# A graph layer and a mixture of experts on one core: other banks for the experts' products in the last part, and a later place for one transpose

## The chip, the cores and the metric

One core of one Trainium2 chip runs the program. The metric is device time in microseconds (us) of one execution; lower is better. The engines are named as in the profile: PE is TensorE (matmuls), PEld its weight loads, DVE is VectorE, ACT is ScalarE, POOL is GpSimd, SP is SyncE, which issues most of the DMAs. Each engine works through its own list of instructions in order; semaphores tie the lists together.

## What is computed

`x` has 6250 rows (nodes) of 256 values. A graph layer over 200000 edges is added to it, then a mixture of eight experts:

```python
x = x + gnn(layernorm(x), node_vec1, src, dst, edge_attr_4, edge_attr_8, ...)
tokens = layernorm(x)
probs = softmax(tokens @ router_w.T)          # 8 experts
rw, re = top_k(probs, 2); rw = rw / rw.sum()
combine[n, re[n]] = rw[n]                     # (N, 8), two nonzero in a row
out = tokens
for e in range(8):
    h = gelu(tokens @ w1[e] + b1[e])          # 256 -> 256
    out = out + combine[:, e:e+1] * (h @ w2[e] + b2[e])
x = x + out
```

Every expert is computed for every row, and `combine` weights its result.

## The kernel before, in words

**Tiling.** The edges are cut into `NG` groups, four groups to a block. The nodes are cut into 25 chunks of `CT = 2` tiles of 128 rows; the last chunk, `LASTC`, has one tile. While a block's edges are gathered (POOL, L776), multiplied (DVE) and summed by node (PE, L656 and L658), the chunks before it go through the experts. `unrolled(step)` writes these steps out one after another. When the last group is through, what is left of the experts has no edge work beside it: experts 5 (its second product) to 7 of chunk c-2, all eight of chunk c-1, all eight of chunk c, with c = `LASTC`. This is the last part, and its order is written out by hand for each engine (PE from L1064, ACT from L880, DVE from L1264).

**One expert.** For expert e of a chunk:

- `up` on PE (L522 to L524, `up_mms`): tokens times w1, twelve matmuls of 256 columns (128 in the last chunk) into the bank `h_ps`, a half of the tensor `pair`. It waits for `gelu_done` of expert e-1, which has read that bank.
- `gelu` on ACT (L570, `gelus`): two activations from `h_ps` to `g_s[e % 2]`, after this `up` and after the `down` of expert e-2, which has read that buffer.
- `down` on PE (L565, `down_mms`): eight matmuls (four in the last chunk) from `g_s` and w2 into the bank `e_ps`. It waits for the gelu of e and for `acc_done` of expert e-1, which has read that bank.
- `take` on DVE (L639, `accumulate`): the rows plus the weight `comb` times `e_ps`, one instruction a tile.

On PE, `up(e)` stands ahead of `down(e-1)`, so that the gelu runs beside a product.

**Once a chunk.** `to_yT` (L479) and `to_o` (L487, L491) finish the graph layer, `residual` and `norm` (DVE, L574 to L592) make the tokens, `turn` (L498) transposes them, `take_tnT` (ACT, L831) copies them, `split` and `upper` (DVE L555, L557, ACT L560) cut them in two parts, `route` (L504) gives the logits, `shift` (DVE, L596, L598), `power` (ACT, L818) and `router` (DVE, L613 to L632, some twenty small instructions in a row) give `comb`. `turn_comb` (PE, L509) transposes `comb` into `misc`, the other half of `pair`; `take_combT` (ACT, L842) copies it; `to_bias` (PE, L514) multiplies it by b2; `add_bias` (DVE, L635) adds that. All these products go into the one bank `misc`.

**Banks.** PSUM has eight banks of 2 KB a partition, all of them in use: `w_ps` (two tensors of two banks each, read by the edge work on DVE), `y_ps` (sums by node, copied by `take_part`, L810), `pair` (two) and `e_ps`. In the last part nothing of the edge work uses `w_ps`, and `y_ps` is read for the last time by the `take_part` at its start.

PE's list for the stretch around the change (c is `LASTC`):

```python
down(c - 1, 0)
route(c, c % 2)
up(c - 1, (c - 1) % 2, 2)
down(c - 1, 1)
pe.wait_ge(shifted, c + 1)
turn_comb(c - 1, (c - 1) % 2)
up(c - 1, (c - 1) % 2, 3)
to_bias(c - 1)
down(c - 1, 2)
pe.wait_ge(bias_added, c)
turn_comb(c, c % 2)
for e in range(4, NE):
    up(c - 1, (c - 1) % 2, e)
    down(c - 1, e - 1)
```

DVE's list there is `take(c-1, 0)`, `shift(c)`, `split(c)`, `take(c-1, 1)`, `add_bias(c-1)`, `router(c)`, `take(c-1, 2)` and on.

Of the kernel before, what the change touches and what calls it, by code (L numbers as in the profile page):

```python
# [11 lines left out]
ALU = mybir.AluOpType  # L12
# [3 lines left out]
P = 128  # L16
# [9 lines left out]
NG = -(-E // GROUP)  # L26
# [71 lines left out]
def gnn_moe(nc, x, z, zt, src, dst, dst_nat, firsts, bases, sh, e8, wlin, wsc, fc0, fc1, w_l20, w_l21,  # L98
# [5 lines left out]
    with ExitStack() as whole:  # L104
# [279 lines left out]
        with ExitStack() as c2:  # L384
# [45 lines left out]
            e_ps = c2.enter_context(nc.psum_tensor("e_ps", [P, CT, D], F32))  # L430

# [25 lines left out]
            def tiles_of(c):  # L457
                return NT - CT * LASTC if isinstance(c, int) and c == LASTC else CT
# [58 lines left out]
            def up_mms(pe, c, k, e, tiles):  # L517
                n = tiles * P
                for m in range(2):
                    for b in range(2):  # L520
                        w_high, w_low = w1_hi[:, e, b, m * P:(m + 1) * P], w1_lo[:, e, b, m * P:(m + 1) * P]
                        pe.matmul(h_ps[:, m, 0:n], w_high, t_hi[k][:, b, 0:n], start=(b == 0), stop=False)  # L522
                        pe.matmul(h_ps[:, m, 0:n], w_high, t_lo[k][:, b, 0:n], start=False, stop=False)  # L523
                        last = pe.matmul(h_ps[:, m, 0:n], w_low, t_hi[k][:, b, 0:n], start=False, stop=(b == 1))  # L524
                last.then_inc(up_mm, 1)
# [36 lines left out]
            def down_mms(pe, c, e, tiles):  # L562
                for t in range(tiles):
                    for m in range(2):
                        last = pe.matmul(e_ps[:, t, :], g_s[e % 2][:, m, t * P:(t + 1) * P], w2_s[:, e, m, :], start=(m == 0), stop=(m == 1))  # L565
                last.then_inc(down_mm, 1)

            def gelus(act, c, e, tiles):
                for m in range(2):
                    last = act.activation(g_s[e % 2][:, m, 0:tiles * P], h_ps[:, m, 0:tiles * P], ACT.Gelu, bias=b1_s[:, e, m:m + 1])  # L570
                last.then_inc(gelu_done, 1)
# [65 lines left out]
            def accumulate(dve, c, k, e, xb, tiles):  # L637
                for t in range(tiles):
                    last = dve.scalar_tensor_tensor(xb[:, t, :], e_ps[:, t, :], comb[k][:, t, e:e + 1], xb[:, t, :], ALU.mult, ALU.add)  # L639
                last.then_inc(acc_done, 1)  # L640
# [29 lines left out]
            with nc.Block() as block:  # L670
# [126 lines left out]
                def _(act):  # L797
                    bad = act.value_load(flag[0:1, 0:1], min_val=0, max_val=1)
                    with act.If(bad == 0):
# [44 lines left out]
                        def gelu(c, e):  # L844
# [38 lines left out]
                        gelu(c - 2, 6)  # L883
# [3 lines left out]
                        gelu(c - 2, 7)  # L887
                        take_yT(c, 1)
                        gelu(c - 1, 0)
                        deviation(c)  # L890
                        power(c - 1)
                        gelu(c - 1, 1)
                        take_tnT(c, c % 2)
                        gelu(c - 1, 2)
# [3 lines left out]
                        gelu(c - 1, 3)  # L898
                        take_combT(c)
                        for e in range(4, NE):  # L900
                            gelu(c - 1, e)
                        for e in range(NE):
                            gelu(c, e)
                    with act.Else():
                        store_xnT(act)
                        for e in range(NE):
                            round_w1(act, e)
                        with act.Fori(0, NGP * GT) as s:
                            act.wait_ge(g_hid, s + 1)
                            act.activation(hid[0][0:RN, 0, 0:P], misc[0:RN, 0:P], ACT.Silu, scale=HID_SCALE).then_inc(g_silu, 1)  # L910
                        with act.Fori(0, NC) as c:
                            for half in range(2):
                                act.wait_ge(yT_mm, 2 * c + half + 1)
                                act.copy(yT[:, 2 * half:2 * half + 2, :], misc[:, :].rearrange("p (k n) -> p k n", k=2)).then_inc(yT_taken, 1)
                            act.wait_ge(var2, c + 1)
                            act.activation(std2[:, :], mv2[:, :, 1], ACT.Sqrt, bias=eps_col[:, 0:1]).then_inc(std_done, 1)
                            act.wait_ge(tnT_mm, c + 1)
                            act.copy(tnT[:, :, :], misc[:, :].rearrange("p (k n) -> p k n", k=2)).then_inc(tnT_taken, 1)
                            act.wait_ge(t_masked, c + 1)
                            round_t(act, c, 0, CW)  # L920
                            act.wait_ge(shifted, c + 1)
                            act.activation(prob[:, :, :], rest[:, :, :], ACT.Exp).then_inc(powered, 1)
                            act.wait_ge(combT_mm, c + 1)
                            act.copy(combT[:, :], misc[0:NE, 0:CW]).then_inc(combT_taken, 1)
                            for e in range(NE):
                                act.wait_ge(up_mm, NE * c + e + 1)
                                gelus(act, c, e, CT)

                @block.tensor
                def _(pe):  # L930
                    bad = pe.value_load(flag[0:1, 0:1], min_val=0, max_val=1)
                    with pe.If(bad == 0):
# [56 lines left out]
                        def up(c, k, e):  # L989
# [9 lines left out]
                        def down(c, e):  # L999
# [66 lines left out]
                        down(c - 2, 5)  # L1066
                        up(c - 2, c % 2, 6)
# [4 lines left out]
                        down(c - 2, 6)  # L1072
                        up(c - 2, c % 2, 7)
                        pe.wait_ge(yT_taken, 2 * c + 1)
                        to_yT(c, c % 2, 1)
                        down(c - 2, 7)
                        up(c - 1, (c - 1) % 2, 0)
# [3 lines left out]
                        up(c - 1, (c - 1) % 2, 1)  # L1081
                        pe.wait_ge(shifted, c)
                        turn(c)
                        down(c - 1, 0)
                        route(c, c % 2)
                        up(c - 1, (c - 1) % 2, 2)
                        down(c - 1, 1)
                        pe.wait_ge(shifted, c + 1)
                        turn_comb(c - 1, (c - 1) % 2)
                        up(c - 1, (c - 1) % 2, 3)  # L1090
# [7 lines left out]
                        up(c, c % 2, 0)  # L1098
                        down(c - 1, NE - 1)
                        for e in range(1, NE):  # L1100
                            up(c, c % 2, e)
                            down(c, e - 1)
                            if e == 2:
                                to_bias(c)
                        down(c, NE - 1)
                    with pe.Else():
# [14 lines left out]
                        with pe.Fori(0, NC) as c:  # L1121
# [18 lines left out]
                            for e in range(NE):  # L1140
                                up_mms(pe, c, 0, e, CT)
                                pe.wait_ge(gelu_done, NE * c + e + 1)
                                down_mms(pe, c, e, CT)
                                pe.wait_ge(acc_done, NE * c + e + 1)
# [3 lines left out]
                def _(dve):  # L1148
                    bad = dve.value_load(flag[0:1, 0:1], min_val=0, max_val=1)
                    with dve.If(bad == 0):  # L1150
# [68 lines left out]
                        def take(c, k, e):  # L1219
# [8 lines left out]
                            accumulate(dve, c, k, e, x_tile(c, k), tiles_of(c))  # L1228
# [38 lines left out]
                        take(c - 2, c % 2, 5)  # L1267
                        split(c - 1, (c - 1) % 2)
                        take(c - 2, c % 2, 6)
                        take(c - 2, c % 2, 7)  # L1270
# [4 lines left out]
                        take(c - 1, (c - 1) % 2, 0)  # L1275
                        shift(c)
                        split(c, c % 2)
                        take(c - 1, (c - 1) % 2, 1)
                        add_bias(c - 1, (c - 1) % 2)
                        router(c, c % 2)  # L1280
                        for e in range(2, NE):
                            take(c - 1, (c - 1) % 2, e)
                        take(c, c % 2, 0)
                        take(c, c % 2, 1)
                        add_bias(c, c % 2)
                        for e in range(2, NE):
                            take(c, c % 2, e)
                    with dve.Else():
# [27 lines left out]
                        with dve.Fori(0, NC) as c:  # L1316
# [18 lines left out]
                            for e in range(NE):  # L1335
# [3 lines left out]
                                accumulate(dve, c, 0, e, X[0], CT)  # L1339
# [75 lines left out]
```

## Time and profile before

| what | value |
|---|---|
| median of 3 runs | 2148.12 us (2147.89 to 2148.21) |
| the profiled execution | 2148.71 us, of it 2146.9 us from the first instruction to the last (the span) |
| PE busy | 1996.2 us, 93% of the span |
| DVE busy | 1718.1 us, 80% |
| POOL busy | 1521.0 us, 71% |
| ACT busy | 739.1 us, 34% |
| mean granted clock of TensorE | 0.974 of full speed |

Times in rows count from the start of the span. Busy time of PE is not time at its peak, since matmuls overlap: the start of the next row tells more than the end of one. The last part runs from about 2071 us to the last instruction on a compute engine at 2141.65 us; the last store and its wait end the span.

### The profile page before, as it was taken

The numbers are of one execution on the slowest core, as the hardware profiler recorded it, in microseconds if no ns is written. First come the engines' busy times: TensorE is split into PE (matmuls) and PEld (weight loads), VectorE is DVE, ScalarE is ACT, GpSimd is POOL, SyncE is SP. The second block draws the span as 40 slices with busy tenths as digits, with TensorE's granted clock in tenths as the row PEclk, the third lists the DMA queues.
The fourth block names the chain that finished last, engine by engine and source line by source line (L and its number), as shares of the span: only waits on it lengthen the run. The fifth ranks groups of instructions, "written<-read, shape, count | busy, mean of one in ns | idle before, by whom it ended". The sixth has DMA issues, their size and how long they took to land.

```text
span 2146.9 us, 58974 instructions
## 1 busy us (share of the span) xinstructions
PE 1996.2 (93%) x22925; PEld 1520.1 (71%) x22925; DVE 1718.1 (80%) x3638; ACT 739.1 (34%) x1176; POOL 1521.0 (71%) x1588
## 2 busy tenths in 40 slices
PE   5567999999999999999999999999999999999998
PEld 5445677677777677777777777777777777777777
DVE  7467887888987987987987987987978987988863
ACT  4211333333333333332342342432433433333432
POOL 1577777777777777777777777777777777777720
PEclk9778999999999999999999999999999999999999
DMA  7745443444444444434444434434434434444410
GB/s 250 253 126 170 125 121 115 130 121 116 130 120 115 128 116 121 127 112 124 126 114 126 125 111 130 124 111 129 125 110 130 125 110 130 125 113 128 120 53 9
DMA packets 130744, 267.99 MB, mean 125 GB/s; under 512 B 38886, under 2 KB 71214, under 8 KB 130254
## 3 DMA queue, kind: packets, MB, share of 16 engines
q0 software_dynamic: 76768, 211.52, 34.1%
q1 hardware_dynamic: 50000, 46.09, 7.1%
q10 hardware_dynamic: 3712, 6.71, 0.9%
q8 instruction: 184, 3.01, 0.6%
q14 instruction: 80, 0.66, 0.1%
HBM read 244.79 MB, written 19.40 MB: 123 GB/s over the span
## 4 chain that ended last, share of the span: by engine, by line
PE 36%; POOL 30%; DVE 16%; issue 14%; DVEq 1%; POOLq 0%; DMA 0%; ACT 0%
POOL xs L776 30%; PE e_ps L565 8%; PE w_ps L948 6%; PE pair L479 4%; DVE mid L650 4%; PE y_ps L658 4%; PE y_ps L656 3%; DVE mid L649 3%; PE pair L522 2%; PE pair L523 2%; PE pair L524 2%; DVE sel L1166 1%; DVE X L639 1%; PE pair L491 1%; DVE mid L648 1%
## 5 line engine op out<-in xcount | busy, mean ns | idle before, releaser
L776 POOL DMA_INDIRECT xs<-h_table,src_s x1564 | 1511.1, 966 | 533.5 <-issue 519.2
L648 DVE TENSOR_TENSOR mid<-w_ps,xs 128x512 f32<-128x512 f32 x392 | 270.0, 689 | 269.6 <-PE w_ps L948 170.3
L948 PE MATMUL w_ps<-fc_s,hid 64*128 64x256 f32 x3136 | 454.7, 409 | 14.1 <-ACT hid L804 14.1
L565 PE MATMUL e_ps<-w_s,g_s 128*128 128x256 f32 x1568 | 394.4, 394 | 2.8 <-DVE X L639 2.1
L650 DVE TENSOR_TENSOR mid<-w_ps,xs 128x768 f32<-128x768 f32 x392 | 371.9, 949 | 0.0
L649 DVE TENSOR_TENSOR mid<-w_ps,xs 128x768 f32<-128x768 f32 x392 | 371.7, 948 | 0.0
L948 PEld LDWEIGHTS w_ps<-fc_s,hid 64*128 64x128 f32 x3136 | 275.8, 190 | 126.5 <-issue 81.3
L658 PE MATMUL y_ps<-mid,sel 128*32 128x128 f32 x9408 | 339.5, 279 | 0.0
L565 PEld LDWEIGHTS e_ps<-w_s,g_s 128*128 128x128 f32 x1568 | 285.8, 192 | 69.6 <-issue 37.1
L658 PEld LDWEIGHTS y_ps<-mid,sel 128*32 128x32 f32 x9408 | 280.7, 113 | 72.0 <-issue 6.3
L804 ACT ACT_TABLE_LOAD x91 | 116.8, 1283 | 556.7 <-PE w_ps L938 543.6
L1166 DVE TENSOR_TENSOR sel<-eq,sh_s 128x256 f32<-128x256 f32 x784 | 296.7, 421 | 11.5 <-DVE eq L1153 1.8
L656 PE MATMUL y_ps<-mid,sel 128*32 128x256 f32 x3136 | 256.5, 399 | 18.1 <-DVE mid L650 18.1
L522 PE MATMUL pair<-t_hi,w_hi 128*128 128x256 f32 (+1 forms) x800 | 245.3, 307 | 0.0
L570 ACT ACTIVATE g_s<-pair,b_s 128x256 f32<-128x256 f32 (+1 forms) x400 | 166.3, 467 | 223.1 <-PE pair L524 222.3
L639 DVE SCALAR_TENSOR_TENSOR X<-e_ps,comb,X 128x256 f32<-128x256 f32 x384 | 167.0, 477 | 74.2 <-PE e_ps L565 70.5
L523 PE MATMUL pair<-t_lo,w_hi 128*128 128x256 f32 (+1 forms) x800 | 225.9, 282 | 0.0
L524 PE MATMUL pair<-t_hi,w_lo 128*128 128x256 f32 (+1 forms) x800 | 225.5, 282 | 0.0
L522 PEld LDWEIGHTS pair<-t_hi,w_hi 128*128 128x128 f32 x800 | 152.2, 190 | 41.5 <-issue 31.7
L523 PEld LDWEIGHTS pair<-t_lo,w_hi 128*128 128x128 f32 x800 | 152.9, 191 | 0.2
L524 PEld LDWEIGHTS pair<-t_hi,w_lo 128*128 128x128 f32 x800 | 152.5, 191 | 0.0
L656 PEld LDWEIGHTS y_ps<-mid,sel 128*32 128x32 f32 x3136 | 62.3, 108 | 111.8 <-issue 55.7
(124 smaller groups left out, 1723.3 us busy)
## 6 DMA issues: line engine op xcount, KB each, us to landing
xs<-h_table,src_s POOLq DMA_INDIRECT x1564
xnT<-xnT_d SPq DMA_DIRECT2D x25, 256.0 KB
e_s<-in_e SPq DMA_DIRECT2D x392, 16.0 KB
h_table<-hrow SPq DMA_DIRECT2D x24, 256.0 KB, 2.8
xnT_d<-X_all ACTq DMA_DIRECT2D x4, 1536.0 KB
X<-in_x SPq DMA_DIRECT2D x24, 256.0 KB, 3.3
out<-X SPq DMA_DIRECT2D x24, 256.0 KB
X_all<-in_x POOLq DMA_DIRECT2D x6, 896.0 KB, 11.8
```

Of the source, the lines that this page charges most:

```text
L522: pe.matmul(h_ps[:, m, 0:n], w_high, t_hi[k][:, b, 0:n], start=(b == 0), stop=False)
L523: pe.matmul(h_ps[:, m, 0:n], w_high, t_lo[k][:, b, 0:n], start=False, stop=False)
L524: last = pe.matmul(h_ps[:, m, 0:n], w_low, t_hi[k][:, b, 0:n], start=False, stop=(b == 1))
L565: last = pe.matmul(e_ps[:, t, :], g_s[e % 2][:, m, t * P:(t + 1) * P], w2_s[:, e, m, :], start=(m == 0), stop=(m == 1))
L648: dve.tensor_tensor(mk[:, :, 0:8:7, :], wk[:, :, 0:2, :], x_rows[:, :, None, 0:MUL].to_broadcast((P, n, 2, MUL)), ALU.mult)
L649: dve.tensor_tensor(mk[:, :, 1:4, :], wk[:, :, 2, None, :].to_broadcast((P, n, 3, MUL)), vec, ALU.mult)
L650: return dve.tensor_tensor(mk[:, :, 4:7, :], wk[:, :, 3, None, :].to_broadcast((P, n, 3, MUL)), vec, ALU.mult)
L656: return pe.matmul(to[:, 0:8:2, :], lhs, m[:, 0:D], start=first, stop=False, skip_group_check=True)
L658: return pe.matmul(to[:, 1:2 * c + 2:2 * c, :], lhs, moving, start=False, stop=False, skip_group_check=True)
L776: pool.indirect_dma_start(xs[v][:, q, pos, :], None, h_table, bass.IndirectOffsetOnAxis(ap=src_s[half][:, r * GT + q * SUBS + pos:r * GT + ...
L948: last = pe.matmul(w_ps[q % 2][:, par, h, :], hid[v][at, h, q * P:(q + 1) * P], fc1_s[at, :], start=True, stop=True)
L1166: last = dve.tensor_tensor(sel[v][:, t:t + n, :, :], eq[:, t:t + n, None, :].to_broadcast((P, n, 4, RANKS)), sh_s[half][:, at + a:at + a + ...
```

## The change

In the last part, and there alone, `up` and `gelu` of expert e use `late_h[e % 2]` (`y_ps` for even experts, `h_ps` for odd ones), and `down` and `take` use `late_e[e % 4]`, the four banks of `w_ps`. With that `up(e)` waits for the gelu of expert e-2 where it waited for that of e-1, and `down(e)` for the `take` of expert e-4 where it waited for that of e-1. One wait is added: before the first `up` into `y_ps` PE waits for the last `take_part`. `turn_comb(c)`, with its wait for `bias_added`, moves on PE from before `up(c-1, 4)` to behind `up(c-1, 6)`, and `take_combT(c)` on ACT from behind the gelu of expert 3 of chunk c-1 to behind that of expert 6. DVE's order stays. The main part computes as before with `h_ps` and `e_ps`.

```diff
+            late_e = [w_ps[k][:, par, :, :] for k in range(2) for par in range(2)]
+            late_h = [y_ps[:, :].rearrange("p (m n) -> p m n", m=2), h_ps]
...
-                            gelus(act, c, e, tiles_of(c))
+                            gelus(act, c, e, tiles_of(c), late_h[e % 2] if late else h_ps)
...
-                        gelu(c - 1, 3)
-                        take_combT(c)
+                        gelu(c - 1, 3, late=True)
                         for e in range(4, NE):
-                            gelu(c - 1, e)
+                            gelu(c - 1, e, late=True)
+                            if e == 6:
+                                take_combT(c)
...
-                            since(pe, gelu_done, NE * c + e)
-                            up_mms(pe, c, k, e, tiles_of(c))
+                            since(pe, gelu_done, NE * c + e - late)
+                            up_mms(pe, c, k, e, tiles_of(c), late_h[e % 2] if late else h_ps)
...
-                            since(pe, acc_done, NE * c + e)
-                            down_mms(pe, c, e, tiles_of(c))
+                            since(pe, acc_done, NE * c + e - 3 * late)
+                            down_mms(pe, c, e, tiles_of(c), late_e[e % 4] if late else e_ps)
...
-                        down(c - 2, 5)
-                        up(c - 2, c % 2, 6)
+                        down(c - 2, 5, late=True)
+                        pe.wait_ge(part_done, NG)
+                        up(c - 2, c % 2, 6, late=True)
...
-                        down(c - 1, 2)
-                        pe.wait_ge(bias_added, c)
-                        turn_comb(c, c % 2)
+                        down(c - 1, 2, late=True)
                         for e in range(4, NE):
-                            up(c - 1, (c - 1) % 2, e)
-                            down(c - 1, e - 1)
+                            up(c - 1, (c - 1) % 2, e, late=True)
+                            if e == 6:
+                                pe.wait_ge(bias_added, c)
+                                turn_comb(c, c % 2)
+                            down(c - 1, e - 1, late=True)
...
-                            accumulate(dve, c, k, e, x_tile(c, k), tiles_of(c))
+                            accumulate(dve, c, k, e, x_tile(c, k), tiles_of(c), late_e[e % 4] if late else e_ps)
```

## Rows read from the trace of the kernel before

**Rows 1.** The page's chain that ended last, by engine, whole span

```profile
PE 36%; POOL 30%; DVE 16%; issue 14%; DVEq 1%; POOLq 0%; DMA 0%; ACT 0%
```

**Rows 2.** Busy time by stretch: busy us (count) each engine, PEclk, DMA share, GB/s

```profile
2105.60:2109.80 4.20, 4.20 (x19) 3.85 (x18) 0.29 (x1) 1.02 (x3) 0.00 (x0) 0.59 0.00 0
2109.80:2113.00 3.20, 3.20 (x21) 2.97 (x21) 0.88 (x2) 0.84 (x2) 0.00 (x0) 1.00 0.02 5
```

**Rows 3.** Timeline of PE, 2095 to 2106: start, duration, work, [idle before, releaser]

```profile
2095.04 0.28 PE L524 MATMUL pair<-t_hi,w_lo 128*128 128x256 f32 x1
2096.09 1.96 PE L565 MATMUL e_ps<-w_s,g_s 128*128 128x256 f32 x8 [0.77 <-DVE X L639]
2097.89 0.38 PE L509 MATMUL pair<-ident,comb 128*8 128x128 f32 x2
2098.23 0.28 PE L523 MATMUL pair<-t_lo,w_hi 128*128 128x256 f32 x1
...
2099.63 1.12 PE L514 MATMUL pair<-b_s,combT 8*128 8x256 f32 x4
2100.69 1.99 PE L565 MATMUL e_ps<-w_s,g_s 128*128 128x256 f32 x8
2105.22 0.27 PE L509 MATMUL pair<-ident,comb 128*8 128x128 f32 x1 [2.54 <-DVE comb L632]
```

**Rows 4.** Timeline of DVE in the same stretch

```profile
2095.07 0.88 DVE L639 SCALAR_TENSOR_TENSOR X<-e_ps,comb,X 128x256 f32<-128x256 f32 x2 [0.49 <-DVE comb L632]
...
2100.80 0.69 DVE L635 TENSOR_TENSOR X<-pair,X 128x512 f32<-128x512 f32 x1 [1.83 <-PE pair L514]
...
2104.91 0.17 DVE L632 TENSOR_TENSOR comb<-pick,top 128x8 f32<-128x8 f32 x1
2105.01 0.88 DVE L639 SCALAR_TENSOR_TENSOR X<-e_ps,comb,X 128x256 f32<-128x256 f32 x2
```

**Rows 5.** Timeline of ACT in the same stretch

```profile
2098.32 0.35 ACT L842 COPY combT<-pair 8x256 f32<-8x256 f32 x1
...
2099.99 0.84 ACT L570 ACTIVATE g_s<-pair,b_s 128x256 f32<-128x256 f32 x2
```

**Rows 6.** Timeline of PE: the products `down` of experts 3, 4 and 5

```profile
2107.64 2.58 PE L565 MATMUL e_ps<-w_s,g_s 128*128 128x256 f32 x8
...
2111.49 1.89 PE L565 MATMUL e_ps<-w_s,g_s 128*128 128x256 f32 x8
...
2114.65 1.89 PE L565 MATMUL e_ps<-w_s,g_s 128*128 128x256 f32 x8
```

**Rows 7.** Timeline of PE in the last chunk: `down`, and the second matmul of the `up` behind it

```profile
2120.83 1.94 PE L565 MATMUL e_ps<-w_s,g_s 128*128 128x256 f32 x8
...
2122.66 0.28 PE L523 MATMUL pair<-t_lo,w_hi 128*128 128x128 f32 x1
...
2136.01 1.08 PE L565 MATMUL e_ps<-w_s,g_s 128*128 128x256 f32 x4
...
2137.05 0.28 PE L523 MATMUL pair<-t_lo,w_hi 128*128 128x128 f32 x1
```

**Rows 8.** Waits, 2119 to 2142: who for whom: total us, times, longest

```profile
PEld pair L522 <- ACT g_s L570: 1.0, 5, 0.2
```

**Rows 9.** Timeline of the end, all engines

```profile
2138.48 0.62 ACT L570 ACTIVATE g_s<-pair,b_s 128x128 f32<-128x128 f32 x2 [1.65 <-PE pair L524]
2139.40 0.48 DVE L639 SCALAR_TENSOR_TENSOR X_last<-e_ps,comb,X_last 128x256 f32<-128x256 f32 x1 [1.79 <-PE e_ps L565]
...
2140.03 1.10 PE L565 MATMUL e_ps<-w_s,g_s 128*128 128x256 f32 x4 [0.67 <-DVE X_last L639]
2141.17 0.48 DVE L639 SCALAR_TENSOR_TENSOR X_last<-e_ps,comb,X_last 128x256 f32<-128x256 f32 x1 [1.29 <-PE e_ps L565]
```

**Rows 10.** Timelines of ACT and PE where the last part begins

```profile
2072.17 0.59 ACT L810 COPY part<-y_ps 128x512 f32<-128x512 f32 x1 [8.39 <-PE y_ps L658]
...
2073.67 0.47 PE L522 MATMUL pair<-t_hi,w_hi 128*128 128x256 f32 x1
```

More of the change, by code:

```diff
@@ L560, in round_t, with down_mms, gelus @@
                 act.copy(t_hi[k][:, :, 0:n], tn[:, :, 0:n]).then_inc(t_hi_done, 1)
-            def down_mms(pe, c, e, tiles):
+            def down_mms(pe, c, e, tiles, to):
                 for t in range(tiles):
                     for m in range(2):
-                        last = pe.matmul(e_ps[:, t, :], g_s[e % 2][:, m, t * P:(t + 1) * P], w2_s[:, e, m, :], start=(m == 0), stop=(m == 1))
+                        last = pe.matmul(to[:, t, :], g_s[e % 2][:, m, t * P:(t + 1) * P], w2_s[:, e, m, :], start=(m == 0), stop=(m == 1))
                 last.then_inc(down_mm, 1)
-            def gelus(act, c, e, tiles):
+            def gelus(act, c, e, tiles, up_ps):
                 for m in range(2):
-                    last = act.activation(g_s[e % 2][:, m, 0:tiles * P], h_ps[:, m, 0:tiles * P], ACT.Gelu, bias=b1_s[:, e, m:m + 1])
+                    last = act.activation(g_s[e % 2][:, m, 0:tiles * P], up_ps[:, m, 0:tiles * P], ACT.Gelu, bias=b1_s[:, e, m:m + 1])
                 last.then_inc(gelu_done, 1)
@@ L635, in bias_add, with accumulate @@
                 dve.tensor_tensor(xb[:, 0:tiles, :], misc[:, 0:tiles * D].rearrange("p (t d) -> p t d", t=tiles), xb[:, 0:tiles, :], ALU.add).then_inc(bias_added, 1)
-            def accumulate(dve, c, k, e, xb, tiles):
+            def accumulate(dve, c, k, e, xb, tiles, down_ps):
                 for t in range(tiles):
-                    last = dve.scalar_tensor_tensor(xb[:, t, :], e_ps[:, t, :], comb[k][:, t, e:e + 1], xb[:, t, :], ALU.mult, ALU.add)
+                    last = dve.scalar_tensor_tensor(xb[:, t, :], down_ps[:, t, :], comb[k][:, t, e:e + 1], xb[:, t, :], ALU.mult, ALU.add)
                 last.then_inc(acc_done, 1)
@@ L882, in _ @@
                         deviation(c - 1)
-                        gelu(c - 2, 6)
+                        gelu(c - 2, 6, late=True)
                         take_tnT(c - 1, (c - 1) % 2)
@@ L926, in _ @@
                                 act.wait_ge(up_mm, NE * c + e + 1)
-                                gelus(act, c, e, CT)
+                                gelus(act, c, e, CT, h_ps)
                 @block.tensor
@@ L987, in to_bias, with up @@
                             bias_mms(pe, c, tiles_of(c))
-                        def up(c, k, e):
+                        def up(c, k, e, late=False):
                             if isinstance(c, int) and c == 0 and e == 0:
@@ L1071, in _ @@
                         to_yT(c, c % 2, 0)
-                        down(c - 2, 6)
-                        up(c - 2, c % 2, 7)
+                        down(c - 2, 6, late=True)
+                        up(c - 2, c % 2, 7, late=True)
                         pe.wait_ge(yT_taken, 2 * c + 1)
                         to_yT(c, c % 2, 1)
-                        down(c - 2, 7)
-                        up(c - 1, (c - 1) % 2, 0)
+                        down(c - 2, 7, late=True)
+                        up(c - 1, (c - 1) % 2, 0, late=True)
                         to_o(c)
@@ L1217, in add_bias, with take @@
                             bias_add(dve, c, x_tile(c, k), tiles_of(c))
-                        def take(c, k, e):
+                        def take(c, k, e, late=False):
                             dve.wait_ge(down_mm, NE * c + e + 1)
@@ L1266, in _ @@
                         norm(c - 1, (c - 1) % 2)
-                        take(c - 2, c % 2, 5)
+                        take(c - 2, c % 2, 5, late=True)
                         split(c - 1, (c - 1) % 2)
-                        take(c - 2, c % 2, 6)
-                        take(c - 2, c % 2, 7)
+                        take(c - 2, c % 2, 6, late=True)
+                        take(c - 2, c % 2, 7, late=True)
                         residual(c, c % 2, 0)
@@ L1274, in _ @@
                         router(c - 1, (c - 1) % 2)
-                        take(c - 1, (c - 1) % 2, 0)
+                        take(c - 1, (c - 1) % 2, 0, late=True)
                         shift(c)
                         split(c, c % 2)
-                        take(c - 1, (c - 1) % 2, 1)
+                        take(c - 1, (c - 1) % 2, 1, late=True)
                         add_bias(c - 1, (c - 1) % 2)
@@ L1281, in _ @@
                         for e in range(2, NE):
-                            take(c - 1, (c - 1) % 2, e)
-                        take(c, c % 2, 0)
-                        take(c, c % 2, 1)
+                            take(c - 1, (c - 1) % 2, e, late=True)
+                        take(c, c % 2, 0, late=True)
+                        take(c, c % 2, 1, late=True)
                         add_bias(c, c % 2)
                         for e in range(2, NE):
-                            take(c, c % 2, e)
+                            take(c, c % 2, e, late=True)
                     with dve.Else():
```

48 lines of the change are left out of this document (24 added, 24 removed).

## The prediction

> **What bounds the kernel now.** First the page's chain of work that ended last: over the whole span it runs through PE, POOL and DVE in turn [rows 1]. The main part is not touched by this change, so only the last part, from 2071 us on, can move. There I read PE's timeline, since every chunk's end hangs on PE's list, and looked only at rows with an idle time in brackets; then for each of them the timeline of the engine named as releaser, to see what that engine did before; last, the granted clock by stretch. PE has two idle times in the last part that the change touches and one more at the very end. The first is 0.77 us ahead of `down(c-1, 1)`: it waits for `take(c-1, 0)`, which DVE can only begin at 2095.07, when the long router chain of that chunk has ended [rows 3, 4]. The second is 2.54 us ahead of `turn_comb(c)`: it waits for `comb` of the last chunk, whose router chain begins on DVE behind `add_bias(c-1)` at 2100.80 and ends with the row at 2104.91 [rows 3, 4]. Behind it, from 2105.6 to 2109.8, PE runs with a granted clock of 0.59, that is at the lower of its levels (1.2 GHz) for nearly all of the time; then it is back at 1.00 (2.4 GHz) [rows 2]. The third is 0.67 us ahead of the very last `down` [rows 9].
>
> PE is otherwise full: at full clock an expert of a two-tile chunk takes 3.16 us, from the `down` at 2111.49 to that at 2114.65 [rows 6]. PE's own pace is the floor that no extra bank lowers.
>
> **The change, part by part.** I follow PE's list from the first stall on, in the profile's times.
>
> *First stall.* In the new kernel `down(c-1, 1)` no longer waits for a `take` of its own chunk. It can follow `up(c-1, 2)`, whose last matmul starts at 2095.04; one matmul's pitch of 0.12 later is 2095.16, against 2096.09 [rows 3]. From there to the bias product PE took 3.54 us (2096.09 to 2099.63), which gives 2098.70. The bias product also needs `take_combT(c-1)` on ACT, which ends at 2098.32 + 0.35 = 2098.67 and hangs on a chain through DVE's `split(c)` and two table loads that the change leaves alone [rows 5]. So it starts at about 2098.72: **0.91 us** gained. Both limits lie 0.03 us apart, so this term cannot grow by much, and if ACT is late it shrinks.
>
> *Second stall.* `down(c-1, 2)` then starts at 2100.69 - 0.91 = 2099.78. With `turn_comb(c)` out of the way, `up(c-1, 4)` follows at once, and `down(c-1, 3)` one expert's pace later, at 2099.78 + 3.16 = 2102.94. Before it started at 2107.64 [rows 6]. That is 4.70 us earlier, 3.79 us more than the first term. **3.79 us.** It holds stall and slow clock in one. What `down(c-1, 3)` needs is there: the gelu of expert 3 ends at 2099.99 + 0.84 = 2100.83 [rows 5], 2.1 us ahead. The bank it writes is free, since it is the fourth one; with one bank it would have to wait for `take(c-1, 2)`, which DVE begins only behind the router chain, at 2105.01 before and 0.9 us earlier now [rows 4]. So the move and the banks need each other here: with the move alone PE would stand still until about 2105.1, not 2102.94, and 2.2 of the 3.79 us would be lost.
>
> *The slow clock's rest.* From `down(c-1, 3)` to `down(c-1, 4)` before took 3.85 us [rows 6], at full clock 3.16: **0.69 us**, if the clock does not fall now. I take it that it does not, as the only long idle time of PE in this stretch is gone.
>
> *`turn_comb(c)` in its new place.* It is one transpose. Before, two of them in a stream (with the `up` behind, to that one's second matmul) made 2.14 us from `down`'s start, 2096.09 to 2098.23 [rows 3], where 1.83 us is seen without, 2120.83 to 2122.66 [rows 7]: 0.31 us for two, so 0.15 to 0.31 for one. **Minus 0.2 us.** `comb` is ready at about 2104.91 + 0.17 - 0.91 = 2104.2, and PE comes to the transpose behind `up(c-1, 6)`, at 2099.78 + 3 x 3.16 = 2109.3 less the few tenths that lie between. Its cover is 5 us. The wait for `bias_added` in front of it is older still. If that cover were gone, `down(c-1, 5)` and all behind it would queue on PE, which is what happens now. On ACT `take_combT(c)` (at most the 0.35 us of the two-tile copy) goes between two gelus of 0.84 us each that are an expert's pace apart [rows 5]: zero.
>
> *DVE.* After the router chain it has two takes to catch up, each 0.88 us [rows 4], in the time in which PE makes an expert in 3.16 us. `down(c-1, 5)` needs only `take(c-1, 1)`, long done. Zero, with four banks.
>
> *The wait for `part_done`.* The last copy of `y_ps` ends at 2072.17 + 0.59 = 2072.76, and PE reaches `up(c-2, 6)` at 2073.67 [rows 10]: 0.9 us of cover by `down(c-2, 5)`. Queued behind it is all of PE's list, but ACT was idle for 8.39 us before that copy, so nothing makes it late. Zero; at most 0.05 us for one more instruction.
>
> *Last chunk.* Here `down` has four matmuls, and the `up` behind it waited each time for the gelu of the expert before: five times 0.2 us on the weight loads [rows 8]. That bounds the gain between 0 and 1.0 us. What it costs on the matmuls is less, as the loads run ahead: four matmuls fewer shorten a `down` by 1.94 - 1.08 = 0.86 us, so `up`'s second matmul should stand 1.83 - 0.86 = 0.97 us behind `down`'s start, and stands at 1.04 [rows 7]. Five times 0.07 is **0.35 us**, which I take, since it is made of matmul starts. Where `up` never waited (chunk c-1, at full pace) a second bank for it gives nothing.
>
> *The end.* The last `down` waited for the take of expert 6 (2139.40 + 0.48 = 2139.88, then 0.15 us to the matmul at 2140.03) [rows 9]. Now it waits for the gelu of expert 7, which ends at 2138.48 + 0.62 = 2139.10, and with the same 0.15 us starts at 2139.25; the `down` ahead of it is then just through. 0.78, rounded **0.8 us** (0.65 to 0.9). The take of expert 6 ends at 2139.88 as before, ahead of the last `down`'s end at some 2140.35, so it does not become the new wait. Store and final wait are as before.
>
> **Sum.** 0.91 + 3.79 + 0.69 - 0.2 + 0.35 + 0.8 = 6.34 us. The profiled execution took 2148.71 us (span 2146.9), so 2142.4; the median of the runs lies 0.59 us below that execution, so the forecast for the median is 2148.12 - 6.34 = **2141.8 us**. By the bounds the gain is 5.8 to 7.2 us. To this I add 1 us either way for a program that is laid out a little differently; the trace cannot show that, and the three runs differ by 0.32 us.
>
> **The rivals.**
>
> *The clock falls anyway.* The granted clock was still 1.00 through the 2.54 us of idle time and fell only once PE was at work again [rows 2]; the records do not say what made it fall. If it comes to the same fall elsewhere, the slow stretch stays. Its price: `up`, `down`, `up` from 2105.22 to 2111.49 took 6.27 us [rows 3, 6]; at full clock it is 3.16 plus an `up` of 1.55 (its second matmul at 2098.23 to the bias product at 2099.63, and some 0.15 for its first), 4.7: 1.5 us. Gain 4.8 us, 2143.3 us. Against it: the fall came right behind the longest idle time that PE had in the last part, and that is gone.
>
> *Only part of the stalls goes.* The removed wait for a take is followed by a late gelu or a late `combT`. ACT has its table loads in the way, and a copy of `combT` that slips by 1 us takes the whole first term; if also the last chunk's `up` and the last `down` gain nothing, because weight loads and matmul ends set them, the gain is 3.79 + 0.69 - 0.2 = 4.3 or less, say 4.0 us, 2144.1 us. For it: the first term's two limits lie 0.03 us apart. Against it: the gelu that the second term needs is 2.1 us early.
>
> *Slower.* PE passes from one bank to the next with every product in six banks, and the clock goes down again and again in the pauses between the groups. In this trace 4.2 us at 0.59 cost 1.5 us, 0.36 us for each. The gain of 6.3 is used up at 17 us at the low level, and all 46 us from 2095 to 2141 would cost 16.6 us: 10 us slower, 2158 us. It decides from 17 us on. The Trainium skill has such a rule, on the page "TensorE: Matmul & The Clock Gate", section "A second HAM failure mode: psum-queue depth-cycling": a kernel that cycled through banks in each iteration had so many small pauses between groups that the clock swung between its levels. By that rule the sum would come out as this rival's. Against it speaks the trace: `up` and `down` already write two banks in turn at 1.00 from 2109.8 on [rows 2], and the change takes waits away from PE and adds one that is covered.
>
> **How the numbers follow.** Forecast 0.80, the clock rival 0.08, the partial one 0.08, slower 0.02, and 0.02 for none of these. A measurement can tell about 0.2%, 4.3 us, so faster means below 2143.8. The forecast and the clock rival lie there, the partial one does not, and a little of the forecast's tail is lost: faster 0.86, same 0.12, slower 0.02. The forecast's own range is 2140.0 to 2143.3; the range takes in the clock rival and the partial one: 2139.9 to 2144.2.
>
> **What would show it.** In the trace of the changed kernel: `down(c-1, 1)` with no idle time before it, some 0.12 us behind the last matmul of `up(c-1, 2)`; no PE idle between `down(c-1, 2)` and `up(c-1, 4)`; granted clock 1.00 from 2093 us to the last `down`; an even pace of 3.16 us from expert 2 to 7; `turn_comb` costing 0.15 to 0.3 us, with `comb` ready some 5 us before; on the weight loads no wait for `g_s` ahead of `up` in the last chunk; the last `down` released by ACT. Wrong would be: a `down` that waits for ACT in chunk c-1, a PEclk below 1 anywhere in the last part, or a last part whose beginning has moved by itself.

## The result

The changed kernel took 2142.46 us in the median of 9 runs (2139.46 to 2143.14) against 2148.12 us before (2145.75 to 2152.24 in 9 runs). The ratio is 0.9973, with a 95% interval of 0.9965 to 0.9981: 5.7 us less (by the interval 4.1 to 7.5), forecast were 6.3 us less and 2141.8 us. The median lies below the 2143.8 us that the prediction set as the bound of "faster"; the upper end of the interval, 2144.0 us, just misses it. A second timing, on another occasion, gave 0.9973 again (0.9962 to 0.9984), on absolute times some 3.5 us higher for both kernels: 2145.91 us against 2151.80.

The profiled execution of the changed kernel has a span of 2141.4 us. In it the last part begins 1.0 us later than in the trace before, so rows are compared by their distance from there: the first `down` of the last part starts at 2073.03 us, before at 2072.03. From that start to the end of the last take on DVE it is 63.23 us now and was 69.62 us. This **length of the last part** is used for every kernel below. It fell by 6.39 us; the sum was 6.34.

PE's timeline around the first stall and the router chain, kernel after (start, duration, work; `down` of experts 1, 2, 3, 4 and 5, with the transposes and the bias product between them):

```profile
2096.16 1.89 PE L567 MATMUL w_ps<-w_s,g_s 128*128 128x256 f32 x8
2097.89 0.38 PE L511 MATMUL pair<-ident,comb 128*8 128x128 f32 x2
...
2099.71 1.13 PE L516 MATMUL pair<-b_s,combT 8*128 8x256 f32 x4
2100.77 2.00 PE L567 MATMUL w_ps<-w_s,g_s 128*128 128x256 f32 x8
...
2104.03 1.89 PE L567 MATMUL w_ps<-w_s,g_s 128*128 128x256 f32 x8
...
2107.19 1.89 PE L567 MATMUL w_ps<-w_s,g_s 128*128 128x256 f32 x8
...
2110.35 0.27 PE L511 MATMUL pair<-ident,comb 128*8 128x128 f32 x1
2110.46 1.89 PE L567 MATMUL w_ps<-w_s,g_s 128*128 128x256 f32 x8
```

No row has an idle time in brackets any more, where [rows 3] had two. DVE's side of it, and ACT's copy of `combT` that holds the bias product:

```profile
2104.99 0.17 DVE L634 TENSOR_TENSOR comb<-pick,top 128x8 f32<-128x8 f32 x1
2105.10 1.86 DVE L641 SCALAR_TENSOR_TENSOR X<-w_ps,comb,X 128x256 f32<-128x256 f32 x4
```

```profile
2099.32 0.34 ACT L844 COPY combT<-pair 8x256 f32<-8x256 f32 x1
```

The row at 2105.10 has `x4`: it holds the takes of experts 2 and 3, one right behind the other, after the router chain. `comb` is ready at 2105.16, PE uses it at 2110.35. Busy time by stretch from the first former stall to the last `down` (length of the stretch, then busy time of PE, PEld, DVE, ACT and POOL, then the granted clock, the DMA share and GB/s):

```profile
2096.10:2110.00 13.90, 13.88 (x86) 12.34 (x86) 8.89 (x35) 6.78 (x13) 0.00 (x0) 1.00 0.01 2
2110.00:2119.70 9.70, 9.70 (x67) 9.07 (x65) 2.63 (x6) 2.43 (x7) 0.00 (x0) 1.00 0.00 0
2119.70:2135.20 15.50, 15.50 (x107) 13.98 (x107) 3.68 (x8) 4.37 (x14) 0.00 (x0) 1.00 0.06 19
```

PE is full at a granted clock of 1.00. And the end, which answers to [rows 9]:

```profile
2133.93 0.62 ACT L572 ACTIVATE g_s<-pair,b_s 128x128 f32<-128x128 f32 x2 [1.58 <-PE pair L526]
...
2134.85 0.48 DVE L641 SCALAR_TENSOR_TENSOR X_last<-w_ps,comb,X_last 128x256 f32<-128x256 f32 x1 [1.72 <-PE w_ps L567]
2135.78 0.48 DVE L641 SCALAR_TENSOR_TENSOR X_last<-w_ps,comb,X_last 128x256 f32<-128x256 f32 x1 [0.45 <-PE w_ps L567]
```

The last two takes now start 0.93 us apart, where it was 1.77. What the last `down` waits for is the gelu of expert 7, as forecast; the wait stands on its weight loads:

```profile
2134.61 0.73 PEld L567 LDWEIGHTS w_ps<-w_s,g_s 128*128 128x128 f32 x4 [0.20 <-ACT g_s L572]
```

### The profile page after: what moved, and what is told of

Same layout as the page of the kernel before. It is cut to its first block, busy times and chain, and to the rows that moved or that the text cites. A ratio compares the mean times of both kernels' runs of the same rounds, so it can differ in the third digit from the quotient of the medians.

```text
span 2141.4 us, 58975 instructions
## 1 busy us (share of the span) xinstructions
PE 1989.1 (93%) x22925; PEld 1518.5 (71%) x22925; DVE 1717.6 (80%) x3638; ACT 738.3 (34%) x1176; POOL 1523.6 (71%) x1588
## 4 chain that ended last, share of the span: by engine, by line
POOL 35%; PE 31%; issue 15%; DVE 14%; DMA 1%; DVEq 1%; POOLq 0%; ACT 0%
POOL xs L778 35%; PE e_ps L567 6%; PE w_ps L951 5%; DVE mid L652 4%; PE pair L481 4%; PE y_ps L660 3%; PE y_ps L658 3%; DVE mid L651 2%; PE pair L524 2%; PE pair L525 1%; DVE sel L1171 1%; PE pair L526 1%; DVE X L641 1%; PE pair L493 1%; DVE mid L650 1%
## 5 line engine op out<-in xcount | busy, mean ns | idle before, releaser
L567 PE MATMUL e_ps<-w_s,g_s 128*128 128x256 f32 x1448 | 364.6, 396 | 0.6 <-DVE X L641 0.6
L567 PEld LDWEIGHTS e_ps<-w_s,g_s 128*128 128x128 f32 x1448 | 265.1, 193 | 63.6 <-issue 34.9
L524 PE MATMUL pair<-t_hi,w_hi 128*128 128x256 f32 (+1 forms) x764 | 234.5, 307 | 0.0
L572 ACT ACTIVATE g_s<-pair,b_s 128x256 f32<-128x256 f32 (+1 forms) x382 | 159.3, 468 | 204.1 <-PE pair L526 203.4
L525 PE MATMUL pair<-t_lo,w_hi 128*128 128x256 f32 (+1 forms) x764 | 215.9, 283 | 0.0
L526 PE MATMUL pair<-t_hi,w_lo 128*128 128x256 f32 (+1 forms) x764 | 215.4, 282 | 0.0
L641 DVE SCALAR_TENSOR_TENSOR X<-e_ps,comb,X 128x256 f32<-128x256 f32 x362 | 157.2, 476 | 53.3 <-PE e_ps L567 50.0
L524 PEld LDWEIGHTS pair<-t_hi,w_hi 128*128 128x128 f32 x764 | 145.4, 190 | 40.2 <-issue 31.6
L525 PEld LDWEIGHTS pair<-t_lo,w_hi 128*128 128x128 f32 x764 | 145.9, 191 | 0.2
L526 PEld LDWEIGHTS pair<-t_hi,w_lo 128*128 128x128 f32 x764 | 145.6, 191 | 0.0
```

The costliest lines, as they stand in the source:

```text
L524: pe.matmul(to[:, m, 0:n], w_high, t_hi[k][:, b, 0:n], start=(b == 0), stop=False)
L525: pe.matmul(to[:, m, 0:n], w_high, t_lo[k][:, b, 0:n], start=False, stop=False)
L526: last = pe.matmul(to[:, m, 0:n], w_low, t_hi[k][:, b, 0:n], start=False, stop=(b == 1))
L567: last = pe.matmul(to[:, t, :], g_s[e % 2][:, m, t * P:(t + 1) * P], w2_s[:, e, m, :], start=(m == 0), stop=(m == 1))
```

## The experiments

Most kernels are built from the changed kernel and differ from it in the last part alone; three are the kernel before once more. The length of the last part is read from one execution each, and so is the clock; where there is an interval, the time was measured too. Three more executions of the kernel before and one more of the banks only stand below the table, in the section on the clock.

| kernel | last part, us | PE waits there for DVE's takes or `comb`, us | clock |
|---|---|---|---|
| before | 69.62 | 0.77, 2.54, 0.67 | falls |
| after | 63.23 | none | 1.00 |
| after once more | 63.25 | none | 1.00 |
| the move only | 67.50 | 0.77, 1.94, 0.67 | 1.00 |
| the banks only | 65.95 | 2.54 | 1.00 |
| move, second bank for `up` only | 67.15 | 0.76, 1.92, 0.67 | 1.00 |
| move, four banks for `down` only | 63.59 | none | 1.00 |
| move, two banks for `down`, two for `up` | 63.24 | none | 1.00 |
| transpose behind expert 4 | 64.60 | 1.1 | 1.00 |
| further reordered | 61.44 | none | 1.00 |

### The same kernel once more

> The changed kernel once more, for its time beside the kernels of the same call. By length of the last part I mean the time from the start of its first product of w2 (down of chunk c-2, expert 5) to the end of the last take on DVE: 69.6 us in the trace before, 63.2 us in the trace after. My theory: 63.2 us again, and 6.3 us less than before in the time. The rival, that some of the gain came from another length of the main part: the start of the last part moves between programs, and the time differs from 6.3 us by that.

Measured: last part 63.25 us; the ratio of times is 0.9973 (0.9962 to 0.9984), 5.8 us less. The last part repeats to 0.02 us. Its start does not: 2073.03 in one execution, 2075.39 in the other. So the main part scatters by microseconds from one execution to the next, with no change in it; the section on the hardware shows where from.

### The move only

```diff
-            late_e = [w_ps[k][:, par, :, :] for k in range(2) for par in range(2)]
-            late_h = [y_ps[:, :].rearrange("p (m n) -> p m n", m=2), h_ps]
+            late_e = [e_ps]
+            late_h = [h_ps]
...
-                            since(pe, gelu_done, NE * c + e - late)
+                            since(pe, gelu_done, NE * c + e)
...
-                            since(pe, acc_done, NE * c + e - 3 * late)
+                            since(pe, acc_done, NE * c + e - 0 * late)
...
```

(where the code picks a bank, it now always takes the only one in the list.)

> Only the later place of the last chunk's transpose; every down writes e_ps and every up h_ps, with the waits of before. My theory: the move needs the banks. The 0.77 us stall stays; down of expert 3 waits for the take of expert 2, which DVE does behind the router chain, so PE stands for some 2.2 us there; 1.6 us of the 3.85 us of stall and slow expert 4 are won, 0.7 us more if the clock does not fall behind the shorter stall, and nothing in the last chunk and at the end. Last part 67.4 us with the clock up, about 68.5 us if it falls. The rival, that the move does it all: 65.1 us.

Measured: last part 67.50 us, and the ratio 0.9996 (0.9987 to 1.0005), which cannot be told from no change. PE and DVE in its trace, `down` of expert 3 and the take in front of it:

```profile
2106.72 0.88 DVE L641 SCALAR_TENSOR_TENSOR X<-e_ps,comb,X 128x256 f32<-128x256 f32 x2
...
2107.74 1.97 PE L567 MATMUL e_ps<-w_s,g_s 128*128 128x256 f32 x8 [1.94 <-DVE X L641]
```

The wait for `comb` has only been exchanged for one for the single bank: the take of expert 2 stands behind the router chain on DVE, ends at 2107.60, and PE starts 0.14 us later. The move does not do it alone.

### The banks only

```diff
+                        pe.wait_ge(bias_added, c)
+                        turn_comb(c, c % 2)
                         for e in range(4, NE):
                             up(c - 1, (c - 1) % 2, e, late=True)
-                            if e == 6:
-                                pe.wait_ge(bias_added, c)
-                                turn_comb(c, c % 2)
```

(and `take_combT(c)` on ACT back behind the gelu of expert 3.)

> Only the banks; the last chunk's transpose stays ahead of up of expert 4. My theory: the first stall goes (0.91 us), the last chunk's up and the end gain 0.41 and 0.8 us, but PE still stands some 2.5 us for comb ahead of expert 4, and the clock falls behind it as before. Last part 67.5 us. The rival, that the banks do the work by themselves: 65 us or less, with granted clock 1.00 all through.

Measured: last part 65.95 us, ratio 0.9986 (0.9977 to 0.9995). The stall is there as expected, but the length is 1.55 us short of my figure, because the clock did not fall behind it:

```profile
2105.91 0.27 PE L511 MATMUL pair<-ident,comb 128*8 128x128 f32 x1 [2.54 <-DVE comb L634]
2107.44 1.89 PE L567 MATMUL w_ps<-w_s,g_s 128*128 128x256 f32 x8
```

From the transpose to `down(c-1, 3)` it is 1.53 us, where the kernel before took 2.42 us (2105.22 to 2107.64, [rows 3, 6]). The same idle time of 2.54 us, to the hundredth, and no slow clock: this was a miss in the expectation, and it opened a question that has its own runs below. What the banks and the move are worth by themselves, at full clock: before, 68.0 us (shown there); the move 0.5, the banks 2.1, both together 4.8 us. The last is 2.2 us more than the sum of the two.

### Which banks

Only the second bank for `up`, with the move:

> The later transpose and two banks for up, but one bank (e_ps) for down. My theory: the second up bank is worth the 0.4 us of the last chunk and no more, so this is the move alone less 0.4 us: last part about 67.0 us with the clock up. The rival, that up's wait for the gelu held PE back elsewhere too: 66 us or less.

Measured 67.15 us: 0.35 us below the move alone, with the same three waits for takes to 0.02 us.

Only the four banks for `down`, with the move:

> The later transpose and four banks for down, but one bank (h_ps) for up. My theory: only the last chunk's six ups lose 0.07 us each, last part 63.6 us. The rival, that PE's weight loads waiting 0.2 us each for the gelu are full price: 64.4 us.

Measured 63.59 us, 0.36 us above the changed kernel. PE's loads wait there for the gelu as before:

```profile
PEld pair L524 <- ACT g_s L572: 1.0, 5, 0.2
```

Five waits of 0.2 us on the loads cost 0.36 us of time, 0.07 each. That was the term of 0.35.

Two banks for `down`:

```diff
-            late_e = [w_ps[k][:, par, :, :] for k in range(2) for par in range(2)]
+            late_e = [w_ps[0][:, par, :, :] for par in range(2)]
...
-                            since(pe, acc_done, NE * c + e - 3 * late)
+                            since(pe, acc_done, NE * c + e - 1 * late)
...
```

(and `late_e[e % 4]` becomes `late_e[e % 2]` in `down` and `take`.)

> As the changed kernel, but down rotates through two banks, not four, so down of e waits for the take of e-2. My theory: two are enough, as the take of expert 2, right behind the router chain, ends some 1.1 us before PE comes to down of expert 4: last part 63.2 us, no wait of PE for DVE there. The rival, that three or four are needed to get past the router chain: a wait for the take ahead of down of expert 4, 64 us or more.

Measured 63.24 us. The third and fourth bank are worth nothing here.

### A short stall

> As the changed kernel, but the last chunk's transpose stands behind up of expert 4 (not 6), so PE comes to it some 1.3 us before comb is ready. It tells what a short stall does to the clock. If only a stall as long as the 2.5 us of before brings the clock down: last part 64.4 us, granted clock 1.00. If any stall of this size does: 65.9 us, with a stretch below 1.

Measured 64.60 us, granted clock 1.00 throughout. The wait that came back:

```profile
PE pair L511 <- DVE comb L634: 1.1, 1, 1.1
```

So behind expert 4 PE still comes 1.1 us too early for `comb`, and the last part is 1.37 us longer than in the changed kernel (64.60 against 63.23): the wait and some 0.3 us more.

### Does the stall bring the clock down?

The kernel before, unchanged, three more executions, and the banks-only kernel once more:

> The kernel before, unchanged. The banks alone kept the 2.5 us stall and their profiled execution showed no fall of the granted clock behind it; that of the kernel before did, and it was worth 1.5 us there. Theory one, the fall follows from this stall in this kernel each time: last part 69.6 us, a stretch near 0.5. Theory two, the same stall brings the clock down in some executions and not in others: last part 68.1 us and clock 1.00 in some.

> The kernel before, unchanged, a second look at the same question: 69.6 us with a fall of the clock behind the 2.5 us stall, or 68.1 us without.

> The kernel before, unchanged, a third look at the same question: 69.6 us with a fall of the clock behind the 2.5 us stall, or 68.1 us without.

> The banks without the later transpose, once more. If the fall of the clock goes with the kernel: 65.9 us again, clock 1.00. If it goes with the execution: either 65.9 us or 67.5 us with a stretch near 0.5 behind the stall.

Measured, in this order: 68.04, 68.03, 69.64 and 67.52 us. `down` of expert 3 and what stands ahead of it, first look (no fall), then third look (fall):

```profile
2104.26 0.27 PE L509 MATMUL pair<-ident,comb 128*8 128x128 f32 x1 [2.54 <-DVE comb L632]
2105.81 1.89 PE L565 MATMUL e_ps<-w_s,g_s 128*128 128x256 f32 x8
```

```profile
2109.39 0.27 PE L509 MATMUL pair<-ident,comb 128*8 128x128 f32 x1 [2.54 <-DVE comb L632]
2111.74 2.67 PE L565 MATMUL e_ps<-w_s,g_s 128*128 128x256 f32 x8
```

Busy time by stretch in that third look and in the banks' second, with the granted clock third from the end:

```profile
2110.00:2112.00 2.00, 2.00 (x11) 2.00 (x10) 0.06 (x1) 0.03 (x1) 0.00 (x0) 0.50 0.00 0
```

```profile
2106.00:2108.00 2.00, 2.00 (x9) 1.91 (x9) 0.00 (x0) 0.50 (x2) 0.00 (x0) 0.50 0.04 8
```

The same kernel, the same idle time of 2.54 us: the clock fell in two of four executions of the kernel before and in one of two of the banks-only kernel. It costs 1.6 us when it falls (69.6 against 68.0, 67.5 against 65.95). The theory that it follows from the stall each time is dead; with the stall it comes in some executions. The three further looks at the kernel before were taken on one chip and went both ways, so it is not the chip that decides.

Of shorter waits the table says little. In the other eight executions the clock did not fall in the last part, but six of them have no wait of PE above 1.11 us there; only two have a longer one, of 1.94 and 1.92 us. The main part of the same traces has many more, and there the clock did fall behind waits of this size. One of them, in the trace of the kernel before, and the granted clock of a stretch soon after it:

```profile
1561.49 0.48 PE L938 MATMUL pair<-e_s,fc_s 16*128 16x256 f32 x2 [1.85 <-DVE X L635]
```

```profile
1563.00:1566.00 3.00, 3.00 (x21) 2.17 (x14) 2.88 (x6) 2.97 (x5) 2.35 (x3) 0.50 0.59 173
```

Counted over all 14 traces, from 250 us to the last part, with the granted clock of the 3 us behind each idle time of PE: of 282 idle times of 0.9 to 1.5 us none was followed by a clock below 1.00; of 200 of 1.5 to 2.6 us 86 were (0.80 or lower in the mean of those 3 us). So the wait of 1.94 us that the move alone leaves may bring the clock down too: its 67.50 us is one execution without a fall, and no execution with one was seen in its last part. The changed kernel has no idle time of PE above 0.94 us in its last part. What decides between a fall and none behind one and the same wait stays open.

### Further along the same way

```diff
                         turn(c - 1)
+                        up(c - 2, c % 2, 7, late=True)
                         pe.wait_ge(tnT_taken, c)
                         to_yT(c, c % 2, 0)
                         down(c - 2, 6, late=True)
-                        up(c - 2, c % 2, 7, late=True)
...
                         to_o(c)
+                        up(c - 1, (c - 1) % 2, 1, late=True)
                         pe.wait_ge(o_taken, c + 1)
                         route(c - 1, (c - 1) % 2)
-                        up(c - 1, (c - 1) % 2, 1, late=True)
+                        down(c - 1, 0, late=True)
                         pe.wait_ge(shifted, c)
                         turn(c)
-                        down(c - 1, 0, late=True)
-                        route(c, c % 2)
                         up(c - 1, (c - 1) % 2, 2, late=True)
+                        route(c, c % 2)
                         down(c - 1, 1, late=True)
+                        up(c - 1, (c - 1) % 2, 3, late=True)
+                        down(c - 1, 2, late=True)
                         pe.wait_ge(shifted, c + 1)
                         turn_comb(c - 1, (c - 1) % 2)
```

(then `up` 4, `down` 3, the bias product of chunk c-1, and experts 5 to 7, with the last chunk's transpose behind `up` of 7; on ACT the two copies of `combT` follow.)

> The changed kernel, with more of PE's order in the last part changed in the same way: up and down products that have all they need are put into the three places where PE still waits (0.94 us before the second half of the graph products, 0.52 us before the logits of chunk c-1, 0.54 us before those of chunk c), and the transposes of both combination weights come later. My theory: PE's waits are what is left, they sum to 2.0 us, so the last part is 61.2 us, and the time some 8.4 us below that before. The rival: ACT's table loads and DVE's router chain of chunk c-1 are the real bound of that stretch, new waits of PE appear behind them, and the last part stays above 62.5 us.

Measured: last part 61.44 us, ratio 0.9969 (0.9957 to 0.9981). Expected was 61.2 us. The last part does not stay above the rival's 62.5 us, but one piece of the rival's mechanism is there. Three waits of 0.94, 0.52 and 0.54 us are gone and one came:

```profile
2103.16 2.00 PE L567 MATMUL w_ps<-w_s,g_s 128*128 128x256 f32 x8 [0.65 <-ACT g_s L572]
```

It is `down` of expert 3, whose gelu (2102.27 to 2103.11) now stands behind a table load of 1.28 us on ACT that begins at 2100.98. 1.8 of the 2.0 us came. The trace shows the last part 1.8 us shorter than in the changed kernel; the timing, 6.7 us less than before with an interval of 4.1 to 9.3, cannot tell the two apart.

## Why the prediction was right, and where it was not

*First stall, 0.91 us.* `down(c-1, 1)` starts 23.13 us after the last part's begin, the bias product 26.68; before it was 24.06 and 27.60. That is 0.93 and 0.92 us. ACT's copy ends at 2099.66 and the bias product starts 0.05 us behind it, as worked out. (Of the "two table loads" in that chain only one, of 1.28 us, lies between DVE's `split(c)` and the copy; the other stands behind the copy, ahead of the gelu of expert 3. The sum does not change by it.)

*Second stall, 3.79 us.* `down(c-1, 3)` starts 31.00 us after the begin, before 35.61: 4.61 us, so 3.69 beyond the first term. The missing 0.1 us is in `down(c-1, 2)`, from which it is 3.26 us to the next and not 3.16: its row has 2.00 us where the others have 1.89. It is the only one of them that stands behind the bias matmuls; why that makes it longer no run shows.

*The slow clock's rest, 0.69 us.* 3.85 became 3.16 (2104.03 to 2107.19): 0.69.

*The transpose, minus 0.2.* 2107.19 to 2110.46 is 3.27: minus 0.11, below the bounds of 0.15 to 0.31. The bound was made from a pair of transposes behind a `down`; the single one follows an `up`.

*Last chunk, 0.35.* The pace is 2.20 us (2129.33 to 2131.53 for `down` of experts 4 and 5) and was 2.27; the kernel with one `up` bank gives 0.36 us for the whole.

*The end, 0.8.* The distance of the last two takes fell by 0.84 us.

*Banks and move need each other.* Shown by the two kernels that have one without the other. The place that I gave for the move alone was off: I wrote that PE stands until about 2105.1, and on the time axis of the trace before it is 2106.04 (2107.74 less 1.70, as that kernel's last part began at 2073.73). I had counted the router chain as 0.9 us earlier, but that is the first term, and it needs the banks too: with the move alone the 0.77 us stall stays, and the chain ends when it did before. Against the 2102.94 of the full change that is 3.1 us lost, 0.9 of the first term and 2.2 of the 3.79 us of the second; `down(c-1, 3)` came 1.60 us earlier than before (34.01 us after the begin against 35.61).

**What was wrong** is the sentence under the term of the second stall, "It holds stall and slow clock in one", as a property of the kernel. The trace before happened to be one of the executions in which the clock fell. The terms 3.79 and 0.69 hold 1.6 us that is there in some executions only (two of the four seen). At full clock the kernel before has a last part of 68.0 us, and the change is worth 4.8 us; with the fall it is worth 6.4. The four looks at the kernel before have a mean of 68.8 us, which gives 5.6 us: 0.7 us less than was forecast. The two timings gave 5.7 and 5.8 us, but their intervals (4.1 to 7.5, 3.4 to 8.2) take in 4.8, 5.6 and 6.4 alike, so they agree with this account and do not show it. That the two traces differ by 6.39 us where the sum says 6.34 is in part luck: sum and comparison rest on the same execution of the kernel before. The "clock falls anyway" rival had the price nearly right (1.5 us) and the direction reversed: the slow stretch did not come back in the new kernel, it was absent half of the time in the old one. The main part of the trace before could have warned me, since there too the clock fell behind some of PE's waits and not behind others of the same length.

*The range.* Redone from the bounds of its terms the gain is 5.7 to 7.1 us, not 5.8 to 7.2. The 1 us added for the rest was too small for the absolute time: three runs of the kernel before differed by 0.32 us, nine by 6.5. That the median of the nine is the same 2148.12 us as that of the three is luck, and with it that 2142.46 us lies near 2141.8: on the second occasion the changed kernel took 2145.91 us, outside the range of 2139.9 to 2144.2. What was forecast and holds is the difference.

The traces agree with the other timings as well, within wide intervals. With 68.8 us for the kernel before they give 1.3 us less for the move only (timed: 0.9, from 2.8 less to 1.1 more), 2.1 us less for the mean of the two looks at the banks only (timed: 3.0, from 1.1 to 4.9), and 7.4 us less for the reordered one (timed: 6.7).

The partial rival had its warning in the right place (ACT's copy and the bias product, 0.05 us apart), and nothing slipped. The slower rival, the clock swinging in the pauses between banks, is refuted by the granted clock of 1.00 all through the last part, with the products in six banks in turn, in both executions of the changed kernel. The rule of the Trainium skill that was weighed ("TensorE: Matmul & The Clock Gate", section "A second HAM failure mode: psum-queue depth-cycling") speaks of small pauses between groups of matmuls; here PE was busy 13.88 of 13.90 us, and the swings that the page reports did not come.

## What to carry to other kernels

A transpose or a small product that needs the end of a long chain on another engine belongs as late in the matmul queue as its own consumers allow; but the products that overtake it must not need a buffer that the same engine frees behind the same chain, so look at what the releasing engine has queued behind the chain before moving anything. Count the banks by that: here two were enough, and the third and fourth gave nothing. And before a stretch of slow clock goes into a sum, look at more than one execution of the kernel for it, and in the same trace at the clock behind other waits of the same length.

## What the runs showed of the hardware

- An idle time of PE of 2.54 us, at the same place in the same program, was followed by a granted clock of 0.50 for 3 to 4 us in three of six executions and by 1.00 in the other three. Where it came, it began 0.4 to 0.5 us after PE was at work again, and it cost 1.6 us.
- Shorter idle times of PE did it too: in the main parts of the 14 traces the granted clock fell behind 86 of 200 idle times of 1.5 to 2.6 us, and behind none of 282 of 0.9 to 1.5 us.
- Weight loads that wait 0.2 us each for a semaphore cost 0.07 us each on the matmuls behind them.
- The main part's length scatters, and it goes with the time of the gathers. In two executions of the kernel before the last part began at 2071.08 and at 2076.19 us, 5.1 us apart; the 1564 gathers on POOL took 966 ns in the mean in one and 970 ns in the other, 6.6 us in sum:

```profile
L776 POOL DMA_INDIRECT xs<-h_table,src_s x1564 | 1510.1, 966 | 532.2 <-issue 519.4 <-DVE mid L650 12.8
```

```profile
L776 POOL DMA_INDIRECT xs<-h_table,src_s x1564 | 1516.7, 970 | 532.1 <-issue 517.2 <-DVE mid L650 14.9
```

In all four executions of that kernel the order is the same: gathers of 1510.1, 1511.1, 1512.2 and 1516.7 us in sum, last part from 2071.08, 2072.03, 2073.14 and 2076.19 us. That is a connection in four executions; what makes the gathers longer, and whether they make all of the difference, no run shows. For a change of 6 us in 2148 it means that one execution tells nothing by its time, and that the length of a stretch, read from its trace, tells it to a few hundredths.
